# Routed experts of one transformer block on one Trainium2 core: gathered rows of 192 words, scattered rows of 208 words, the residual rows and the block matrix loaded during routing

## The chip, the cores and the metric

The kernel runs on one core of one Trainium2 chip. The metric is the device time of one execution in microseconds (us), lower is better. All arithmetic that matters here is in float32, so a word is 4 bytes.

## What is computed

Tokens h [2, 2048, 192] go through an embedding, an attention layer (12 heads, causal) and a routed feed-forward layer with 8 experts. The last layer is the one that the change touches. Cut to what matters:

```python
x     = layernorm(h)
probs = softmax(x @ Wg + bg)                    # 8 experts, the best one is used
comb  = one_hot(argmax(probs)) * max(probs)
hid   = gelu(x @ W1[e] + b1[e])                 # 192 -> 768
y     = hid @ W2[e] + b2[e]                     # 768 -> 192
ffn   = y * comb
v     = clip(ffn @ Wv + bv, -3, 3)              # one number per token
mask  = sigmoid(x @ Wm + bm) >= its 204th largest in the sequence
gr, gi = diagonal of the inverse of (tridiagonal(v) - i)     # over the sequence
feats = clip(stack([gr, gi]) * mask, -10, 10)
out   = h + ffn + bk_scale * (feats @ Wo + bo)
```

## The kernel before, in words

There are 4096 tokens, 32 tiles of 128. After the attention, `mix_and_norm` makes h and x = layernorm(h) for four tiles at a time (a quad, 8 of them), and SyncE (the queue SP) stores them to a DRAM tensor `x_rows`, one row per token, so that rows can be gathered later. A row has 448 words: x (columns 0 to 191), the last 64 words of x once more (columns 192 to 255), and h in columns 256 to 447. In the code these are the stores at L815 (h, out of the tile `H`), L817 and L818 (x, out of the tile `VALL`, called XN2 there), and three small ones each for the padding rows.

The function `tail` has three stages.

1. Routing (about 920 to 955 us). VectorE (DVE) and TensorE (PE) work out which expert each token goes to. The tokens are sorted by expert into 39 slots of 128 places; every slot has one expert. `source_rows` holds for each slot the rows of `x_rows` to gather and `slot_rows` the rows of `y_rows` to scatter to. SP meanwhile loads the first four slots' weights (`weights(0)` to `weights(3)`, L1080) and the scores of all tokens (L1099, L1100), which DVE later compares.

2. The expert stage (961 to 1197 us), one pass per slot s:
   - GpSimd (POOL) gathers 128 rows of `x_rows` into `xs` (L1136, an indirect DMA; four buffers),
   - PE transposes them (`turn`, L1167 and L1168) into PSUM, and DVE copies both halves to `xs_t` in one instruction (`tile`, L1326). The second half holds 64 features twice, in partitions 0 to 63 and 64 to 127, since the second part of the up projection takes its weights from either half of the partitions,
   - PE multiplies by W1 (`up`, L1176 and L1179), ScalarE applies gelu (L1233), PE multiplies by W2 (`down`, L1188),
   - DVE makes the row to scatter (`rows_out`, L1333 to L1343): it adds b2, forms v, and writes h + top_p * y and v into `ys`, a row of 193 words. h comes with the gathered row,
   - POOL scatters the 128 rows to `y_rows` (L1157) and then issues the gather of slot s + 4,
   - SP loads the expert's weights of slot s + 4 (1251 KB, four buffers) when b2 of slot s has been added,
   - DVE also compares one tile of scores with all scores of its sequence (`count_above`, L935), in 32 of the 39 slots.

   The order on each engine is fixed by the program. PE runs `up(s+1)`, `turn(s+2)`, `down(s)`; DVE runs `tile(s+2)`, `rows_out(s)`, `count_above(s-4)`; POOL runs scatter s, gather s + 4.

3. The end (1197 to 1258 us). SP reads the v column of `y_rows` back, DVE runs the two recurrences, PE transposes the features, and 12 matrix products (L1221, 65 x 128 by 65 x 512) with the block matrix `blocks` (65 x 6144 words, stored in the tile `H`) give the feature term. DVE adds each to the rows read back from `y_rows` (L1414), and SP stores two results of 512 columns at a time (L1127). `blocks` is loaded in four pieces after the weights of slots 7, 11, 15 and 19 (L1106).

Three lines of the expert stage matter most, the waits ahead of a gather and the loop on POOL:

```python
                    if s >= DEEP:
                        pool.wait_ge(t_full, s - DEEP + 1)
                        pool.wait_ge(y_ready, s - DEEP + 1)
...
                for s in range(SLOTS):
                    pool.wait_ge(y_ready, s + 1)
                    pool.indirect_dma_start(io["y_rows"][:, :], bass.IndirectOffsetOnAxis(index[:, s:s + 1], 0), ys[:, s % 2, :], None).then_inc(y_out[s % 2], 16)
                    if s + DEEP < SLOTS:
                        gather(s + DEEP)
```

Of the kernel before, what the change touches and what calls it, by code (L numbers as in the profile page):

```python
# [12 lines left out]
P = 128  # L13
# [750 lines left out]
def mix_and_norm(nc, io, mem, new_sem):  # L764

    H, AO, XN2, PSB, ident, LG = mem["H"], mem["AO"], mem["VALL"], mem["PSB"], mem["ident"], mem["LG"]
    with ExitStack() as ctx:
# [23 lines left out]
        with nc.Block() as block:  # L791
            @block.sync
            def _(sp):
# [11 lines left out]
                for first, n in ((0, PAD), (PAD + S, 2 * PAD), (B * BROWS - PAD, PAD)):  # L805
                    sp.dma_start(io["x_rows"][first:first + n, 0:D], XN2[0:n, 0, :]).then_inc(mem["x_stored"], 16)
                    sp.dma_start(io["x_rows"][first:first + n, D:2 * P], XN2[0:n, 0, P:D]).then_inc(mem["x_stored"], 16)
                    sp.dma_start(io["x_rows"][first:first + n, 2 * P:2 * P + D], XN2[0:n, 0, :]).then_inc(mem["x_stored"], 16)
                for q in range(NQ):
# [146 lines left out]
W_AT = {7 + 4 * n: n for n in range(4)}  # L956
WPARTS = 6


def tail(nc, io, mem, new_sem, out):  # L960


    H, Y, PSB, ident, LG = mem["H"], mem["AO"], mem["PSB"], mem["ident"], mem["LG"]
    top_p, score, rank = mem["top_p"], mem["score"], mem["rank"]
    logits, z = LG[:, 0:NT, 0:E], LG[:, 0:NT, E]
    with ExitStack() as ctx:
# [66 lines left out]
        blocks_in, win_in = new_sem("blocks_in"), new_sem("windows_in")  # L1033
# [3 lines left out]
        feat_full, row_ready, stored = new_sem("feats_full"), new_sem("row_ready"), new_sem("stored")  # L1037
# [32 lines left out]
        with nc.Block() as block:  # L1070
            @block.sync
            def _(sp):
# [16 lines left out]
                sp.dma_start(pot[:, PAD + S:PAD + S + PAD], edge[:, 1, :]).then_inc(edge_out, 16)  # L1089
                sp.wait_ge(table_ready, 1)  # L1090
# [40 lines left out]
            def _(pool):  # L1131
                def gather(s):
                    if s >= DEEP:
                        pool.wait_ge(t_full, s - DEEP + 1)
                        pool.wait_ge(y_ready, s - DEEP + 1)
# [14 lines left out]
                pool.wait_ge(mem["x_stored"], 16 * (3 * NQ + 9))  # L1150
# [11 lines left out]
            def _(pe):  # L1162
                def turn(s):
                    pe.wait_ge(x_in[s % DEEP], 16 * (s // DEEP) + 16)
                    if s >= 2:
                        pe.wait_ge(t_ready, s - 1)
                    pe.transpose(tbank(s)[:, 0:P], xs[:, s % DEEP, 0:P], ident[:, :])  # L1167
                    pe.transpose(tbank(s)[:, P:2 * P], xs[:, s % DEEP, P:2 * P], ident[:, :]).then_inc(t_full, 1)  # L1168

                def up(s):  # L1170
                    pe.wait_ge(w_in[s % DEEP], 16 * (s // DEEP) + 16)
                    pe.wait_ge(t_ready, s + 1)
# [44 lines left out]
                pe.wait_ge(blocks_in, 64)  # L1217
# [22 lines left out]
            def _(dve):  # L1240
# [72 lines left out]

                k.on(dve.memset(state[:, 0:2, :, :, :], 0.0))
# [7 lines left out]
                def tile(s):  # L1322
# [3 lines left out]
                    dve.tensor_copy(xt[:, s % 2, :, :].rearrange("p a t -> p (a t)"), tbank(s)).then_inc(t_ready, 1)  # L1326

                def rows_out(s):
# [9 lines left out]
                    if s >= 2:  # L1338
# [4 lines left out]
                    dve.scalar_tensor_tensor(out=ys[:, s % 2, 0:D], in0=yb[:, s % 2, :], scalar=tp[:, s:s + 1], in1=xs[:, s % DEEP, 2 * P:2 * P + D],  # L1343
                                             op0=ALU.mult, op1=ALU.add).then_inc(y_ready, 1)
# [178 lines left out]
```

## Time and profile before

| | us |
|---|---|
| median of 3 runs | 1264.12 |
| lowest and highest of the runs | 1263.96, 1265.89 |
| the profiled execution, whole | 1259.94 |
| its span, first to last instruction | 1258.2 |
| PE busy | 1007.8 |
| DVE busy | 868.3 |
| ScalarE busy | 558.4 |
| POOL busy | 304.9 |

The profiled execution is one more run than the three; its time is 4.2 us below their median. The span is what the trace covers, so 1.7 us of the execution lie outside it. PE's mean granted clock over the span is 0.861 of full speed. An engine's busy time is summed over stages with different limits; the change touches the stages from about 840 us on.

### The profile page before, as it was taken

How to read it: one execution, taken by the hardware profiler on the slowest of the kernel's cores; microseconds unless marked ns; L12 is line 12 of the kernel's file. 1: busy time of each engine (PE TensorE's matmuls, PEld its weight loads, DVE VectorE, ACT ScalarE, POOL GpSimd, SP SyncE). 2: the span in 40 equal slices, each digit the busy share in tenths (PEclk: the TensorE clock that was granted, in tenths of full speed). 3: DMA queues.
4: the chain of work that ended last, by engine and by line, in shares of the span. 5: the costliest groups of instructions: out<-in, count | busy, mean ns of one | idle time of the engine just before them, and what ended most of it. 6: DMA issues, size and time to landing. Idle time of an engine off the chain costs nothing. (4 is left out here: it accounts for less than half of the span.)

```text
span 1258.2 us, 19354 instructions
## 1 busy us (share of the span) xinstructions
PE 1007.8 (80%) x7041; PEld 530.6 (42%) x7041; DVE 868.3 (69%) x1965; ACT 558.4 (44%) x827; POOL 304.9 (24%) x361
## 2 busy tenths in 40 slices
PE   3988899888888888888888899678737777787806
PEld 2773222322322232232222223167737676777802
DVE  3868867898888989888778876133361467667754
ACT  6121434465675667567446788623211223222300
POOL 6531222112411341331351001200011233333300
PEclk9885857898998999999789999976756989999955
DMA  6430102001220221122031000012235889988642
GB/s 146 111 97 34 33 32 76 29 20 48 74 68 1 67 75 48 46 71 72 2 120 33 2 1 2 6 50 88 66 124 194 259 265 282 285 263 278 209 109 100
DMA packets 92099, 122.20 MB, mean 97 GB/s; under 512 B 21529, under 2 KB 81422, under 8 KB 91626
## 3 DMA queue, kind: packets, MB, share of 16 engines
q1 hardware_dynamic: 86106, 105.08, 27.0%
q0 software_dynamic: 5904, 15.95, 4.4%
q8 instruction: 54, 0.88, 0.3%
q14 instruction: 35, 0.29, 0.1%
HBM read 93.56 MB, written 27.43 MB: 96 GB/s over the span
## 5 line engine op out<-in xcount | busy, mean ns | idle before, releaser
L732 DVE TENSOR_REDUCE piece_max<-PSB 128x1 f32<-128x512 f32 (+2 forms) x960 | 519.5, 602 | 95.6 <-PE PSB L650 57.0
L705 ACT ACTIVATE probs<-PSB 128x1024 f32<-128x1024 f32 x480 | 414.4, 896 | 269.2 <-PE PSB L670 266.2
L650 PE MATMUL PSB<-KT,QT 48*128 48x512 f16 (+2 forms) x960 | 305.7, 382 | 66.3 <-DVE piece_max L732 51.7
L670 PE MATMUL PSB<-QT,KT 50*128 50x512 f16 x960 | 288.6, 371 | 6.5 <-ACT probs L705 6.0
L686 PE MATMUL PSB<-probs,VG 128*32 128x512 f32 (+3 forms) x1920 | 243.8, 582 | 0.3 <-POOL probs L627 0.3
L650 PEld LDWEIGHTS PSB<-KT,QT 48*128 48x128 f16 x960 | 78.0, 96 | 339.7 <-DVE piece_max L732 270.9
L627 POOL TENSOR_SCALAR_AFFINE_SELECT probs<-probs 128x512 f32<-128x512 f32 x96 | 61.1, 636 | 402.6 <-ACT probs L705 402.6
L1233 ACT ACTIVATE hidden<-PSB,expert_w 128x128 f32<-128x128 f32 x234 | 64.8, 376 | 204.4 <-PE PSB L1179 204.4
L670 PEld LDWEIGHTS PSB<-QT,KT 50*128 50x128 f16 x960 | 77.3, 96 | 49.9 <-ACT probs L705 45.1
L1188 PE MATMUL PSB<-expert_w,hidden 128*128 128x192 f32 x468 | 87.7, 339 | 0.0
L653 PE MATMUL PSB<-masks,mask_rows 64*128 64x128 bf16 x384 | 86.2, 234 | 0.0
L1188 PEld LDWEIGHTS PSB<-expert_w,hidden 128*128 128x128 f32 x468 | 80.3, 200 | 0.1
L1157 POOL DMA_INDIRECT y_rows<-ys,slot_rows x39 | 38.5, 987 | 154.3 <-DVE ys L1343 154.3
L935 DVE TENSOR_SCALAR_CACHE_REDUCE above<-score_all,score 128x2048 f32<-128x2048 f32 x32 | 74.9, 2340 | 0.0
L654 PE MATMUL PSB<-masks,mask_rows 64*128 64x64 bf16 x384 | 74.4, 199 | 0.0
L686 PEld LDWEIGHTS PSB<-probs,VG 128*32 128x32 f32 x1920 | 39.5, 111 | 58.5 <-issue 43.2
L1176 PE MATMUL PSB<-xs_t,expert_w 128*128 128x128 f32 x468 | 60.4, 280 | 0.0
L1176 PEld LDWEIGHTS PSB<-xs_t,expert_w 128*128 128x128 f32 x468 | 58.3, 195 | 1.4 <-issue 1.3
L600 POOL TENSOR_TENSOR x_sin<-x_turned,rope 128x512 f32<-128x512 f32 x20 | 25.4, 1270 | 137.4 <-DVE x_turned L729 137.4
L1167 PE MATMUL PSB<-ident,xs 128*128 128x128 f32 x39 | 13.4, 343 | 52.5 <-DMA xs<-x_rows,source_rows 47.4
L1333 DVE TENSOR_TENSOR ys_biased<-PSB,expert_w 128x192 f32<-128x192 f32 x39 | 13.9, 358 | 52.9 <-PE PSB L1188 52.9
L654 PEld LDWEIGHTS PSB<-masks,mask_rows 64*128 64x128 bf16 x384 | 39.4, 104 | 20.4 <-issue 5.0
(247 smaller groups left out, 1170.8 us busy)
## 6 DMA issues: line engine op xcount, KB each, us to landing
expert_w<-in_experts SPq DMA_DIRECT2D x39, 1251.0 KB, 8.7
rope<-in_rope SPq DMA_DIRECT2D x24, 512.0 KB, 3.3
parts<-rotated_split SPq DMA_DIRECT2D x48, 256.0 KB, 2.3
QT<-parts SPq DMA_DIRECT2D x144, 32.0 KB, 1.8
KT<-parts SPq DMA_DIRECT2D x144, 32.0 KB, 1.8
x_rows<-H SPq DMA_DIRECT2D x8, 384.0 KB, 3.5
x_rows<-VALL SPq DMA_DIRECT2D x8, 384.0 KB, 2.7
AO<-y_rows SPq DMA_DIRECT2D x4, 768.0 KB, 7.5
```

Source lines behind the costliest of these rows:

```text
L627: pool.affine_select(out=diag, in_=diag, compare_op=ALU.is_ge, fill=0.0, base=0, pattern=[[0, GH], [1, P]], channel_multiplier=-1).then_in ...
L650: mm = pe.matmul(bank[:, 0:w], QT[at, r % 2, pr, q0:q0 + P], KT[at, r % 2, pr, k0:k0 + w], start=True, stop=kc != c)
L653: pe.matmul(bank[:, w - P:w], mem["mask_rows"][at, 0, :], mem["masks"][at, 0, :], start=False, stop=False)
L654: mm = pe.matmul(bank[:, w - 64:w], mem["mask_rows"][at, 1, :], mem["masks"][at, 1, 64:P], start=False, stop=True)
L670: mm = pe.matmul(sbank(pr)[:, par, q0:CH], KT[at, r % 2, pr, j * P:(j + 1) * P], QT[at, r % 2, pr, c * CH + q0:(c + 1) * CH], start=True, ...
L686: mm = pe.matmul(obank[32 * h:32 * h + 32, q0:CH], VG[:, r % 2, j, h, :], probs[:, step % NBUF, h, q0:CH], start=j == 0, stop=j == CT * (c ...
L705: act.activation(probs[:, step % NBUF, 2 * pr:2 * pr + 2, q0:CH], sbank(pr)[:, :, q0:CH], ACT.Exp, scale=1.0 / HD ** 0.5).then_inc(p_full, 1)
L732: dve.tensor_reduce(tops[:, h * CT + qt, kc:kc + 1], ring(item)[:, 0:piece_width(c, qt, kc)], AX.X, ALU.max).then_inc(ring_free, 1)
L935: dve.tensor_scalar(above[:, :], mem["score_all"][:, b, :], mem["score2"][:, b, j:j + 1], None, ALU.is_gt, ALU.add, accum_out=mem["rank"][ ...
L1176: pe.matmul(hchunk(s, m), w1a(s, m), xt[:, s % 2, 0, :], start=m < 2, stop=False, skip_group_check=True)
L1188: mm = pe.matmul(ybank(s), hid[:, s % 2, m, :], w2(s, m), start=m == 0, stop=m == HC - 1)
L1233: act.activation(hid[:, s % 2, m, :], hchunk(s, m), ACT.Gelu_apprx_tanh, bias=w[:, s % DEEP, ATB1 + m:ATB1 + m + 1]).then_inc(act_done, 1)
```

## The change

Five edits.

- A row of `x_rows` has 192 words (768 bytes) in place of 448 (1792 bytes). h goes to a DRAM tensor of its own, `h_rows`, with a semaphore of its own. Of three stores per quad two are left, and of nine for the padding three. `xs` shrinks with it.
- `turn` transposes 64 columns in its second instruction, and DVE doubles them: three copies per slot in place of one (128 x 128, 64 x 128, 64 x 128).
- `rows_out` multiplies by top_p and no longer adds h, so the gather's wait for `y_ready` goes. A row of `y_rows` has 208 words (832 bytes) in place of 193 (772); the 15 words behind v are set to zero once.
- `h_rows` is read into `VALL` (called H2) and `blocks` into `H`, by SP at the start of the tail, ahead of the first weights. The four loads of `blocks` during the expert stage go.
- At the end DVE adds H2 in a second instruction for each of the 12 results, one result behind the first.

```diff
@@ mix_and_norm, SyncE
                 for first, n in ((0, PAD), (PAD + S, 2 * PAD), (B * BROWS - PAD, PAD)):
                     sp.dma_start(io["x_rows"][first:first + n, 0:D], XN2[0:n, 0, :]).then_inc(mem["x_stored"], 16)
-                    sp.dma_start(io["x_rows"][first:first + n, D:2 * P], XN2[0:n, 0, P:D]).then_inc(mem["x_stored"], 16)
-                    sp.dma_start(io["x_rows"][first:first + n, 2 * P:2 * P + D], XN2[0:n, 0, :]).then_inc(mem["x_stored"], 16)
...
-                    sp.dma_start(io["x_rows"][here, 2 * P:2 * P + D].rearrange("(t p) d -> p t d", p=P), H[:, at, :]).then_inc(mem["x_stored"], 16)
+                    sp.dma_start(io["h_rows"][here, :].rearrange("(t p) d -> p t d", p=P), H[:, at, :]).then_inc(mem["h_stored"], 16)
                     sp.wait_ge(xq_kept, q + 1 + START)
                     sp.dma_start(io["x_rows"][here, 0:D].rearrange("(t p) d -> p t d", p=P), XN2[:, at, :]).then_inc(mem["x_stored"], 16)
-                    sp.dma_start(io["x_rows"][here, D:2 * P].rearrange("(t p) d -> p t d", p=P), XN2[:, at, P:D]).then_inc(mem["x_stored"], 16)
@@ tail, tiles
-        xs = sb("xs", [P, DEEP, 2 * P + D])
+        xs = sb("xs", [P, DEEP, D])
-        yb, ys = sb("ys_biased", [P, 2, D]), sb("ys", [P, 2, D + 1])
+        yb, ys = sb("ys_biased", [P, 2, D]), sb("ys", [P, 2, YROW])
@@ tail, SyncE
                 sp.dma_start(pot[:, PAD + S:PAD + S + PAD], edge[:, 1, :]).then_inc(edge_out, 16)
+                sp.wait_ge(mem["x_stored"], 16 * (NQ + 3))
+                sp.wait_ge(mem["h_stored"], 16 * NQ)
+                for n in range(4):
+                    b, part = divmod(n, 2)
+                    sp.dma_start(H2[:, 8 * n:8 * n + 8, :], token_rows("h_rows", b)[:, 8 * part:8 * part + 8, :]).then_inc(h_in, 16)
+                sp.dma_start(blocks, io["feature_blocks"]).then_inc(blocks_in, 16)
                 sp.wait_ge(table_ready, 1)
                 weights(0)
...
-                sp.wait_ge(mem["x_stored"], 16 * (3 * NQ + 9))
                 for s in range(DEEP, SLOTS):
                     weights(s)
-                    if s in W_AT:
-                        cols = slice(W_AT[s] * NT * D // 4, (W_AT[s] + 1) * NT * D // 4)
-                        sp.dma_start(blocks[:, cols], io["feature_blocks"][:, cols]).then_inc(blocks_in, 16)
@@ tail, GpSimd
                         pool.wait_ge(t_full, s - DEEP + 1)
-                        pool.wait_ge(y_ready, s - DEEP + 1)
@@ tail, TensorE
                     pe.transpose(tbank(s)[:, 0:P], xs[:, s % DEEP, 0:P], ident[:, :])
-                    pe.transpose(tbank(s)[:, P:2 * P], xs[:, s % DEEP, P:2 * P], ident[:, :]).then_inc(t_full, 1)
+                    pe.transpose(tbank(s)[0:D1, P:2 * P], xs[:, s % DEEP, P:D], ident[:, :]).then_inc(t_full, 1)
...
                 for n in range(OUTS):
                     if n >= 7:
-                        pe.wait_ge(row_ready, n - 6)
+                        pe.wait_ge(drained, n - 6)
@@ tail, VectorE
+                k.on(dve.memset(ys[:, :, D + 1:YROW], 0.0))
...
-                    dve.tensor_copy(xt[:, s % 2, :, :].rearrange("p a t -> p (a t)"), tbank(s)).then_inc(t_ready, 1)
+                    dve.tensor_copy(xt[:, s % 2, 0, :], tbank(s)[:, 0:P]).then_inc(t_ready, 1)
+                    dve.tensor_copy(xt[0:D1, s % 2, 1, :], tbank(s)[0:D1, P:2 * P]).then_inc(t_ready, 1)
+                    dve.tensor_copy(xt[D1:P, s % 2, 1, :], tbank(s)[0:D1, P:2 * P]).then_inc(t_ready, 1)
...
-                    dve.scalar_tensor_tensor(out=ys[:, s % 2, 0:D], in0=yb[:, s % 2, :], scalar=tp[:, s:s + 1], in1=xs[:, s % DEEP, 2 * P:2 * P + D],
-                                             op0=ALU.mult, op1=ALU.add).then_inc(y_ready, 1)
+                    dve.tensor_scalar(ys[:, s % 2, 0:D], yb[:, s % 2, :], tp[:, s:s + 1], None, ALU.mult).then_inc(y_ready, 1)
...
-                for n in range(OUTS):
-                    dve.wait_ge(feat_full, n + 1)
-                    dve.wait_ge(y_in[n // 3], 16)
-                    at = slice(512 * n, 512 * n + 512)
-                    dve.tensor_tensor(flat[:, at], PSB[:, n % 7, :], flat[:, at], ALU.add).then_inc(row_ready, 1)
+                h2 = H2[:, :, :].rearrange("p t d -> p (t d)")
+                dve.wait_ge(h_in, 64)
+                for n in range(OUTS + 1):
+                    if n < OUTS:
+                        dve.wait_ge(feat_full, n + 1)
+                        dve.wait_ge(y_in[n // 3], 16)
+                        at = slice(512 * n, 512 * n + 512)
+                        dve.tensor_tensor(flat[:, at], PSB[:, n % 7, :], flat[:, at], ALU.add).then_inc(drained, 1)
+                    if n:
+                        dve.wait_ge(drained, n)
+                        at = slice(512 * n - 512, 512 * n)
+                        dve.tensor_tensor(flat[:, at], flat[:, at], h2[:, at], ALU.add).then_inc(row_ready, 1)
```

Where the change moves instructions, the orders of the engines show it. The words in brackets are the semaphores that an instruction waits for. First SyncE's queue at the start of the tail, before the change, from the first weights to the first load of `blocks`:

```order
L1080 DMA expert_w<-in_experts 128x6x417 [waits table_ready]
...
L1094 DMA score_rows<-score_rows_sb 32x128 [waits sT_ready]
...
L1099 DMA score_all<-score_rows 128x2048 [waits score_out]
L1099 DMA score_all<-score_rows 128x2048
L1100 DMA score<-score_rows 128x2x16
...
L1106 DMA H<-in_feature_blocks 65x1536
```

The same queue with the change:

```order
L1091 DMA VALL<-h_rows 128x1536 [waits h_stored,x_stored]
L1091 DMA VALL<-h_rows 128x1536 x3
L1092 DMA H<-in_feature_blocks 65x6144
...
L1097 DMA score_rows<-score_rows_sb 32x128 [waits sT_ready]
...
L1102 DMA score_all<-score_rows 128x2048 [waits score_out]
L1102 DMA score_all<-score_rows 128x2048
L1103 DMA score<-score_rows 128x2x16
```

Five loads now stand ahead of the first weights, and no load of the block matrix stands between the later weights.

Second, GpSimd's order in the expert stage before (scatter of slot 0, gather of slot 4, scatter of slot 1, gather of slot 5):

```order
L1157 DMA y_rows<-ys,slot_rows 9216x193 [waits y_ready,index_ready]
L1136 DMA xs<-x_rows,source_rows 128x448 [waits y_ready,xs_t_full]
L1157 DMA y_rows<-ys,slot_rows 9216x193 [waits y_ready]
L1136 DMA xs<-x_rows,source_rows 128x448 [waits y_ready,xs_t_full]
```

And with the change:

```order
L1155 DMA y_rows<-ys,slot_rows 9216x208 [waits y_ready,index_ready]
L1134 DMA xs<-x_rows,source_rows 128x192 [waits xs_t_full]
L1155 DMA y_rows<-ys,slot_rows 9216x208 [waits y_ready]
L1134 DMA xs<-x_rows,source_rows 128x192 [waits xs_t_full]
```

Nothing is moved: each gather still stands behind the scatter of four slots before it, and that scatter waits for `y_ready`.

Third, VectorE at the very end with the change, from the next to last result on:

```order
L1417 TENSOR_TENSOR AO<-PSB,AO 128x512 [waits y_in3,feats_full]
L1421 TENSOR_TENSOR AO<-AO,VALL 128x512 [waits feats_drained]
L1417 TENSOR_TENSOR AO<-PSB,AO 128x512 [waits y_in3,feats_full]
L1421 TENSOR_TENSOR AO<-AO,VALL 128x512 [waits feats_drained] x2
```

Before, only the first kind (then L1414) stood there, so two additions now follow the last one out of PSUM.

## Rows read from the trace of the kernel before

**Rows 1.** Stretches: us from the start, length, each engine's busy time, PEclk, DMA share, GB/s.
```profile
core 0: us, PE busy (x) PEld busy (x) DVE busy (x) ACT busy (x) POOL busy (x), PEclk, DMA share, GB/s
925.00:930.00 5.00, 0.92 (x3) 0.15 (x1) 3.87 (x15) 0.00 (x0) 0.00 (x0) 0.50 0.00 0
935.00:940.00 5.00, 0.00 (x0) 0.00 (x0) 4.96 (x4) 0.00 (x0) 2.28 (x1) 0.50 1.01 352
961.20:1081.66 120.46, 94.36 (x736) 87.46 (x736) 66.02 (x155) 31.55 (x114) 33.46 (x35) 0.94 0.81 244
1081.66:1185.91 104.25, 84.83 (x686) 78.81 (x685) 76.60 (x163) 30.50 (x111) 36.17 (x37) 0.98 0.88 279
```
**Rows 2.** The tile xs: instructions with min/median/max ns and first and last start.
```profile
L1167 PE MATMUL PSB<-ident,xs x39: 327/328/477, 961.2 to 1185.9; 128*128 128x128 f32 x39
DMA to landing us min/median/max: 3.7/5.8/9.3
```
**Rows 3.** The chain that ended last, one loop of it: start us, us, what.
```profile
1099.22 0.33 PE PSB L1167
...
1099.66 1.97 PE PSB L1188 x12
...
1101.65 0.37 DVE ys_biased L1333
...
1103.64 0.99 POOL y_rows L1157
...
1104.93 5.64 DMA xs<-x_rows,source_rows
...
1110.61 0.33 PE PSB L1167
```
**Rows 4.** The same chain, the gathers near a load of blocks.
```profile
991.37 8.57 DMA xs<-x_rows,source_rows
...
1000.42 3.65 PE PSB L1188 x12
...
1017.50 9.27 DMA xs<-x_rows,source_rows
...
1039.15 7.12 DMA xs<-x_rows,source_rows
...
1069.11 7.98 DMA xs<-x_rows,source_rows
```
**Rows 5.** SyncE's issues in order of time, the first weights and the loads of blocks.
```profile
924.10 0.26 SPq L1089 DMA_DIRECT2D potential<-edge  x1
933.34 1.62 SPq L1080 DMA_DIRECT2D expert_w<-in_experts  x2
...
989.04 0.56 SPq L1106 DMA_DIRECT2D H<-in_feature_blocks  x1
...
1015.18 0.55 SPq L1106 DMA_DIRECT2D H<-in_feature_blocks  x1
```
**Rows 6.** The embedding's gathers of 192-word rows (tile tok_i), issue to landing.
```profile
DMA to landing us min/median/max: 3.3/3.8/6.7
```
**Rows 7.** VectorE's groups by shape, 920 to 1259 us: busy us, mean ns.
```profile
L1326 DVE COPY xs_t<-PSB 128x256 f32<-128x256 f32 x39 | 16.5, 422 | 33.8 <-PE PSB L1168 33.7
L1343 DVE SCALAR_TENSOR_TENSOR ys<-ys_biased,slot_top_p,xs 128x192 f32<-128x192 f32 x39 | 16.4, 420 | 1.4
L1414 DVE TENSOR_TENSOR AO<-PSB,AO 128x512 f32<-128x512 f32 x12 | 8.3, 692 | 13.3 <-PE PSB L1221 13.3
L1304 DVE TENSOR_TENSOR AO<-lines,line_f 128x512 f32<-128x512 f32 x8 | 4.9, 677 | 0.0
L1409 DVE COPY gT<-PSB 65x128 f32<-65x128 f32 x1 | 0.3, 288 | 0.6 <-PE PSB L1215 0.6
```
**Rows 8.** The chain at the end: start us, us, what.
```profile
1233.58 20.86 PE PSB L1221 x24
1254.46 0.69 DVE AO L1414
```

More of the change, by code:

```diff
@@ L955 @@
 OUTS = NT * D // 512
-W_AT = {7 + 4 * n: n for n in range(4)}
 WPARTS = 6
+YROW = 208
 def tail(nc, io, mem, new_sem, out):
-    H, Y, PSB, ident, LG = mem["H"], mem["AO"], mem["PSB"], mem["ident"], mem["LG"]
+    H, H2, Y, PSB, ident, LG = mem["H"], mem["VALL"], mem["AO"], mem["PSB"], mem["ident"], mem["LG"]
     top_p, score, rank = mem["top_p"], mem["score"], mem["rank"]
@@ L1032, in tail @@
         biased, y_ready = new_sem("y_biased"), new_sem("y_ready")
-        blocks_in, win_in = new_sem("blocks_in"), new_sem("windows_in")
+        h_in, blocks_in, win_in = new_sem("h_in"), new_sem("blocks_in"), new_sem("windows_in")
         y_in = [new_sem(f"y_in{n}") for n in range(4)]
@@ L1036, in tail @@
         g_ready, gT_full, gT_ready = new_sem("g_ready"), new_sem("gT_full"), new_sem("gT_ready")
-        feat_full, row_ready, stored = new_sem("feats_full"), new_sem("row_ready"), new_sem("stored")
+        feat_full, drained, row_ready, stored = new_sem("feats_full"), new_sem("feats_drained"), new_sem("row_ready"), new_sem("stored")
         ranks, totals, st = PSB[:, 0, 0:NT * E].rearrange("p (t e) -> p t e", e=E), PSB[:, 1, 0:NT * E].rearrange("p (t e) -> p t e", e=E), PSB[:, 2, 0:P]
@@ L1149, in _ @@
                 pool.tensor_tensor(sends[:, :, 1, :], in_slot[:, :, :], top_p[:, :].unsqueeze(2).broadcast_to([P, NT, SLOTS]), ALU.mult).then_inc(top_sent, 1)
-                pool.wait_ge(mem["x_stored"], 16 * (3 * NQ + 9))
+                pool.wait_ge(mem["x_stored"], 16 * (NQ + 3))
                 pool.wait_ge(source_ready, 1)
@@ L1165, in turn @@
                     if s >= 2:
-                        pe.wait_ge(t_ready, s - 1)
+                        pe.wait_ge(t_ready, 3 * s - 3)
                     pe.transpose(tbank(s)[:, 0:P], xs[:, s % DEEP, 0:P], ident[:, :])
-                    pe.transpose(tbank(s)[:, P:2 * P], xs[:, s % DEEP, P:2 * P], ident[:, :]).then_inc(t_full, 1)
+                    pe.transpose(tbank(s)[0:D1, P:2 * P], xs[:, s % DEEP, P:D], ident[:, :]).then_inc(t_full, 1)
                 def up(s):
                     pe.wait_ge(w_in[s % DEEP], 16 * (s // DEEP) + 16)
-                    pe.wait_ge(t_ready, s + 1)
+                    pe.wait_ge(t_ready, 3 * s + 3)
                     if s >= 2:
@@ L1216, in _ @@
                 pe.wait_ge(gT_ready, 1)
-                pe.wait_ge(blocks_in, 64)
+                pe.wait_ge(blocks_in, 16)
                 for n in range(OUTS):
                     if n >= 7:
-                        pe.wait_ge(row_ready, n - 6)
+                        pe.wait_ge(drained, n - 6)
                     pe.matmul(PSB[:, n % 7, :], gT[:, :], blocks[:, 512 * n:512 * n + 512], start=True, stop=True).then_inc(feat_full, 1)
@@ L1423, in new_sem @@
             return c.enter_context(nc.semaphore(name))
-        for name, shape, dt in (("x_rows", [B * BROWS, 2 * P + D], fp32), ("y_rows", [(B * BROWS + SLOTS * P), D + 1], fp32),
+        for name, shape, dt in (("x_rows", [B * BROWS, D], fp32), ("y_rows", [(B * BROWS + SLOTS * P), YROW], fp32), ("h_rows", [B * BROWS, D], fp32),
                                 ("score_rows", [B, S], fp32), ("potential", [B * BROWS, 1], fp32),
@@ L1451, in lm_tower @@
         mem["score2"] = sb("score2", [P, B, TB])
-        mem["x_stored"] = new_sem("x_stored")
+        mem["x_stored"], mem["h_stored"] = new_sem("x_stored"), new_sem("h_stored")
         mix_and_norm(nc, io, mem, new_sem)
```

## The prediction, made before the changed kernel had run

> **What bounds the kernel now.** I looked first at the stretches of the tail, then at the tile `xs`, then at the chain that ended last. The expert stage runs from the first transpose at 961.2 to the last at 1185.9 us [rows 2], 38 slot steps in 224.7 us, 5.91 us each. In its second part, 18 slots from 1081.66 on, a slot takes 104.25 / 18 = 5.79 us, while PE is busy 84.83 / 18 = 4.71 us, DVE 76.60 / 18 = 4.26 us and the 16 DMA engines 0.88 of the time [rows 1]. So no compute engine fills a slot; the reader should see that DMA comes nearest.
>
> The chain says how DMA holds the stage. It is a loop over two slots [rows 3]: transpose of slot s + 2, `down(s)`, the DVE work of slot s, the scatter on POOL, the gather of s + 4, and then the transpose of s + 4. From 1099.22 to the gather's issue at 1104.93 are 5.71 us of work, and the gather takes 5.64 us to land; the loop closes at 1110.61, 11.39 us for two slots. Over all 39 gathers the landing is 3.7 at best, 5.8 in the median, 9.3 at worst [rows 2]. The landing time of the gather is therefore half of the loop, and each us that it loses comes back once per two slots. There are 35 gathers inside the loop, so about 17 loops.
>
> Four links of the chain are longer than the rest: 8.57, 9.27, 7.12 and 7.98 us [rows 4]. Two of them began 2.3 us behind a load of `blocks` (989.04 and 991.37, 1015.18 and 1017.50) [rows 4, 5]; the other two loads stand in the same relation to the other two, one of them issued while the gather was on its way. Waiting also lowers PE's clock: the 12 `down` matmuls behind the first of them took 3.65 us, against 1.97 in an ordinary loop [rows 3, 4].
>
> **The change, part by part.** The sum is made against the profiled execution's 1259.94 us.
>
> *The loads of `blocks` leave the expert stage.* Excess over the median landing: 2.8 + 3.5 + 1.3 + 2.2 = 9.8 us, and 1.7 us for the slow `down`. All of it is on the chain. **Minus 11.5**; if some of that excess has another cause, minus 8.
>
> *A gathered row shrinks from 1792 to 768 bytes.* The gather moves 229 KB before and 98 KB after. What its landing becomes is not in the trace of this stage. Below it is bounded by the embedding's gathers of rows of just this size on less loaded engines: 3.8 us median [rows 6], 2.0 us less. Above it is bounded by no gain, 5.8 us, should the weights' traffic alone set it. At the 279 GB/s of the stretch [rows 1] the bytes alone are 0.82 us before and 0.35 after, 0.47 less. The other 1.5 us of the distance to 3.8 is contention with the weights; the gather has fewer turns to wait for, and I let a fifth to a quarter of it go, 0.35. The scattered rows grow by 8% on the same queue, 8 KB or 0.03 us, which I leave in the rounding. I take 0.8 us, nearer to the ceiling than to the embedding's row, since the weights (1251 KB per slot) stay and a faster loop loads the engines more per us. 17 loops by 0.8: **minus 13.5**. The ends are 0 and 17 x 2.0 = 34. At 0.8 a slot takes (11.58 - 0.8) / 2 = 5.4 us, at 2.0 it takes 4.8, which is just above PE's 4.71, so the low end is also where PE takes over.
>
> *The wait for `y_ready` ahead of a gather goes.* Nothing: the gather still stands behind the scatter of slot s on POOL, and that scatter waits for the same value. No gather is issued earlier by this edit.
>
> *DVE per slot.* Two copies more. The nearest row is a copy of 65 x 128 out of PSUM at 0.288 us, the copy that goes took 0.422 [rows 7]. Three of them standing alone would be 0.86; issued back to back they overlap in part, and I take 0.7, so 0.3 more. The multiplication alone instead of multiply and add saves perhaps 0.05 of 0.420. DVE comes to 4.5 us per slot, under 5.4. The copies run while PE does `down` (1.97 us), which covers 0.7. Costed at nothing; without the cover (a late DVE) it would be 0.3 x 39 = 12 us.
>
> *PE's second transpose* halves its output and is not the longer part. Nothing.
>
> *Stores of `x_rows` and `h_rows`.* One store less per quad on SP, in a stage that waits for computation. The padding of `ys` is one small memset while the first gathers are under way. Nothing for both.
>
> *The loads ahead of the first weights.* h is 3.15 MB, `blocks` 65 x 24,576 bytes = 1.60 MB, together 4.75 MB. SP is free after 924.1 and issues the first weights at 933.3 [rows 5]; in between the DMA engines move nothing [rows 1]. At the 352 GB/s that the weights reach there [rows 1] the new loads take 13.5 us, to about 938, and the four weights and the scores, 5.1 + 2.1 MB, shift by some 5 us behind them. Weights 0 are then in at about 942, and the first `up` is at 962. What may suffer is the first gather, issued at 955.27 among the last of the scores. **Plus 0.5**, between 0 and 3.
>
> *The end.* PE's 24 passes take 20.86 us, 1.74 per result [rows 8]. DVE adds 0.69 per result, and now a second addition; the nearest row for one of 512 columns is 0.677, or 0.61 apart when in a row (4.9 us for 8) [rows 7]. 0.69 + 0.63 is under 1.74, so ten of them hide. Behind the last result two remain, since the addition for result 10 stands behind the one out of PSUM for result 11: **plus 1.2**.
>
> Sum: -11.5 - 13.5 + 0.5 + 1.2 = -23.3, which gives 1236.6 for such an execution. The median of the runs is 4.2 us over the profiled one, so I forecast **1240.8**.
>
> **The rivals.**
>
> *A. The queue empties and the gather lands as in the embedding.* Less traffic shortens queues more than in proportion. For it: the landing varies from 3.7 to 9.3, a sign of queueing. Against it: the weights stay. Landing 3.9 to 4.4, 1.7 us less per loop, minus 29; sum -39, 1225.
>
> *B. The landing is mostly fixed and the bytes hardly matter.* For it: the embedding's gathers took 3.8 us even with small rows. Then only the loads of `blocks` count: -11.5 + 1.7 = -9.8, and with up to 0.3 us per loop (5 us) -15. That is 1249 to 1254. The Trainium skill ("DMA: Bandwidth & Descriptors", section "Anatomy of one DMA — SWDGE (gpsimd) path") gives a fixed part of about 2.0 us and bytes over 436 GB/s. By that rule 131 KB fewer save an estimated 0.30 us a gather, 5 us in all, and the sum would be -15 in place of -23. The rule's whole time for the old gather would be 2.5 us, and the trace shows 5.8, so its fixed part at least doesn't describe a loaded stage.
>
> *C. The first weights come late.* The five new loads stand ahead of them in SP's queue. The first `up` at about 962 needs weights 0, so it is late once the 4.75 MB take over 962 - 924 - 4 = 34 us, under 140 GB/s. To use up the whole 23 us they would have to take some 57 us, 83 GB/s; at 75 GB/s, 63 us, the kernel comes to 1270, slower than before. For it: `blocks` has only 65 rows, and so may not spread over all engines. Against it: the stretch in which the weights run alone shows 352 GB/s.
>
> *D. The transfers are hidden anyway.* If the gather's landing on the chain is only where an equal wait for weights would show next, removing bytes moves the wait and not the end: within 2 us of 1264. Against it: no wait of PE for weights is on the chain in this stage, and 4.7 us of PE per slot is 1.1 under the slot.
>
> **How the numbers follow.** Forecast 60%, A 17%, B 15%, D 3%, C 5%. A measurement of this kernel can tell about 0.2%, 2.5 us, from no change. Faster by more than that: the forecast, A and B, 0.92. Within it: D, 0.03. Slower: C, 0.05. The forecast's own range is 1230 to 1248 (0.4 to 1.3 us per loop). The range of 8 in 10 reaches down past the middle of A and up through B: 1221 to 1255.
>
> **What would show it.** Right: the gather's landing falls to about 5.0 us in the median, none of the chain's gathers is over 8, the slot step is near 5.4 us and the last transpose comes about 24 us earlier; DVE's part of a slot rises by some 0.25 us and the end is 1.2 us longer. B would show landings still at 5.5 and more, and slots of 5.7. A would show landings near 4 and PE busy for 9 tenths of the stage. C would show the first `up` far behind 962. The forecast is wrong as a whole if the loop no longer runs through the gather but through weights or DVE, with slots still at 5.8.

## The result, and the profile after

| | before | changed |
|---|---|---|
| median of the runs, us | 1265.01 (4 runs) | 1252.56 (4 runs) |
| lowest, highest | 1263.96, 1272.72 | 1248.30, 1255.23 |
| profiled execution, whole | 1259.94 | 1255.23 |
| its span | 1258.2 | 1253.1 |

The ratio of the runs is 0.9885 with a 95% interval of 0.9837 to 0.9934, about 14.5 us less; it leaves out runs over 1.5% above the fastest of their kernel, which count as a slower state, and is not the quotient of the medians, which are 12.5 us apart. Six more runs of the changed kernel, beside 23 of the kernel before, gave 0.9872 (0.9808 to 0.9935). The direction was forecast, and the time lies inside the range of 8 in 10 (1221 to 1255), near its upper end and past the forecast's own 1230 to 1248; the gain is some 9 us smaller than the sum said. What the profile says about that has three parts.

First, the tile `xs` of the changed kernel, in the columns of [rows 2] (xcount: min/median/max ns, first and last start):

```profile
L1165 PE MATMUL PSB<-ident,xs x39: 327/328/476, 974.2 to 1179.9; 128*128 128x128 f32 x39
DMA to landing us min/median/max: 3.9/4.3/6.1
```

The expert stage, from the first transpose to the last, takes 205.7 us in place of 224.7, 5.41 per slot step (5.4 was forecast). No gather takes over 6.9 us on the chain; the longest was 9.27 before [rows 4]. But the first transpose comes at 974.2 and not at 961.2: 13 of the 19 us that the stage gained had been lost by then.

Second, the loop in the chain that ended last, which answers to [rows 3]:

```profile
1159.33 0.33 PE PSB L1165
...
1159.77 1.98 PE PSB L1186 x12
...
1161.77 0.37 DVE ys_biased L1334
...
1163.66 0.99 POOL y_rows L1155
...
1164.95 5.41 DMA xs<-x_rows,source_rows
...
1170.41 0.33 PE PSB L1165
```

It is the same loop: 5.62 us from transpose to gather issue (5.71 before) and 5.41 for the gather. The bytes of the gather fell to less than half, and its landing in this one loop by only some 4%. Over the chain's gathers it fell by 11%: there were 18 of 6.12 us in the mean before, and there are 13 of 5.46 now. The row of the tile `xs` seems to say more, a median that fell from 5.8 to 4.3. It must not be read so: the trace of the changed kernel lacks some of the events that tell of a landing, and the row counts only the gathers of a buffer whose events are all there, here 10 of the 39, where it counted all 39 before. Of the 36 gathers whose own 16 events are all on record, the median is 5.4 us.

Third, the end and the start of the tail. The end of the chain answers to [rows 8]:

```profile
1227.32 20.86 PE PSB L1219 x24
1248.18 0.02 issue
1248.20 0.69 DVE AO L1417
1248.89 0.60 DVE AO L1421
1249.49 0.60 DVEq L1067
```

Behind the last product stand 0.69 us of the old addition and two new ones of 0.60 (the last row carries the second one's time). SyncE's issues at the start of the tail answer to [rows 5]:

```profile
937.01 2.00 SPq L1091 DMA_DIRECT2D VALL<-h_rows  x4
939.06 0.41 SPq L1092 DMA_DIRECT2D H<-in_feature_blocks  x1
945.87 1.59 SPq L1077 DMA_DIRECT2D expert_w<-in_experts  x2
```

The first instruction of the routing on VectorE begins at 932.8 here and at 920.3 before, and from there to the first transpose are 41.4 us, against 40.9. So the 4.75 MB ahead of the first weights cost next to nothing, and the end costs about 1 us, as forecast. The 12.5 us were lost before the tail began, in stages whose compute the change doesn't touch. Ten of them were lost in `mix_and_norm`, from its first projection to the tail; the first row is of the kernel before, the second of the changed kernel (length, busy times, then PEclk, DMA share, GB/s):

```profile
823.00:920.30 97.30, 77.03 (x376) 70.51 (x376) 31.71 (x113) 28.65 (x53) 8.14 (x9) 0.69 0.26 78
```

```profile
825.50:932.80 107.30, 87.55 (x376) 79.12 (x376) 31.75 (x112) 28.64 (x53) 8.09 (x8) 0.60 0.19 60
```

The stage is 10.0 us longer, and TensorE is busy 10.5 us longer for the same 376 matmuls, at a mean granted clock of 0.60 in place of 0.69 (0.50 is the lower of its two levels, 1.2 GHz; 1.00 the upper, 2.4 GHz). VectorE and ScalarE did the same work in the same time, and the DMA engines were busy for 0.26 and 0.19 of it. Whether the new stores do this, or whether it falls out differently each time, was the first thing to settle.

### The profile page after: what moved, and what is told of

The parts are those of the page before. It is cut to its first block and busy times, and to the rows that moved or that the text cites. A ratio compares the mean times of both kernels' runs of the same rounds, so it can differ in the third digit from the quotient of the medians.

```text
span 1253.1 us, 19398 instructions
## 1 busy us (share of the span) xinstructions
PE 1017.3 (81%) x7041; PEld 535.0 (43%) x7041; DVE 884.4 (71%) x2056; ACT 558.4 (45%) x827; POOL 304.2 (24%) x361
## 5 line engine op out<-in xcount | busy, mean ns | idle before, releaser
L670 PEld LDWEIGHTS PSB<-QT,KT 50*128 50x128 f16 x960 | 77.4, 96 | 51.1 <-ACT probs L705 44.9
L909 DVE TENSOR_TENSOR H<-H,PSB 128x768 f32 x8 | 7.6, 954 | 63.1 <-PE PSB L842 63.1
L1134 POOL DMA_INDIRECT xs<-x_rows,source_rows x39 | 38.0, 974 | 28.6 <-DVE source_rows L1307 17.0
```

The costliest lines, as they stand in the source:

```text
L670: mm = pe.matmul(sbank(pr)[:, par, q0:CH], KT[at, r % 2, pr, j * P:(j + 1) * P], QT[at, r % 2, pr, c * CH + q0:(c + 1) * CH], start=True, ...
```

## The experiments

One table carries most readings. Every row is one profiled execution: when the tail began (first instruction of the routing on VectorE), the expert stage from first to last transpose, what follows the last transpose, the number of gathers on the chain and their mean landing (with the one ahead of the first transpose), and the median of the runs. Two profiles of the same kernel show how far a stage repeats: within 4 us.

| kernel | tail begins | expert stage | after it | gathers on the chain, mean | median of runs |
|---|---|---|---|---|---|
| before | 920.3 | 224.7 | 72.3 | 18, 6.12 | 1265.0 (4) |
| changed | 932.8 | 205.7 | 73.2 | 13, 5.46 | 1252.6 (4) |
| before_again | 921.0 | 221.1 | 72.0 | 16, 5.85 | 1264.2 (10) |
| again (changed) | 934.1 | 202.8 | 73.3 | 14, 5.39 | 1250.7 (6) |
| blocks_early | 922.8 | 216.9 | 72.3 | 18, 5.66 | 1258.2 (12) |
| before_208 | 920.4 | 216.5 | 72.2 | 15, 6.06 | 1260.3 (10) |
| wide_gather | 917.5 | 212.7 | 73.3 | 17, 5.55 | 1252.8 (12) |
| rows_193 | 922.6 | 212.9 | 73.3 | 15, 5.87 | 1253.5 (4) |
| rows_193_again | 922.2 | 214.2 | 73.6 | 17, 5.82 | 1253.4 (10) |
| rows_256 | 924.6 | 209.7 | 73.6 | 18, 5.33 | 1253.5 (10) |
| gather_first | 932.9 | 184.1 | 73.8 | 1, 6.06 | 1233.6 (6) |
| gather_first_wide | 928.4 | 193.7 | 73.3 | 1, 7.27 | 1233.1 (4) |
| gather_first_dup | 923.4 | 187.2 | 73.3 | 1, 6.22 | 1226.8 (4) |
| gather_first_end | 929.3 | 181.5 | 72.7 | 1, 6.02 | 1230.6 (6) |

### The changed kernel again, and the kernel before again

No edit in either.

> The changed kernel unaltered, to see how its stages vary from one execution to the next. Theory G (the gain is all in the expert stage; the 12.5 us lost ahead of the tail in the first profile are TensorE's granted clock in mix_and_norm, which falls out differently from run to run): the expert stage, first to last transpose, again takes 204 to 209 us; the tail begins anywhere between 918 and 933 us; the median of the runs stays near 1252 with a spread of 6 us or more. Theory S (the new stores of h_rows and x_rows slow mix_and_norm by themselves): the tail begins at 930 or later again, and the runs lie within 3 us of 1252.

> The kernel before unaltered, for a second profile of its stages and more runs. Theory G (what lies ahead of the tail varies with TensorE's granted clock and not with the kernel): the tail may begin anywhere between 917 and 935 us; the expert stage takes 220 to 228 us. Theory S (the new stores of h_rows and x_rows make the stage ahead of the tail longer): the tail begins at 917 to 923 us again, as in the three profiles of kernels with the old stores.

```profile
L1165 PE MATMUL PSB<-ident,xs x39: 327/329/476, 975.5 to 1178.3; 128*128 128x128 f32 x39
DMA to landing us min/median/max: 4.7/5.6/6.4
```

That is `xs` of the repeated changed kernel: the stage took 202.8 us with a median landing of 5.6 us, where the first profile had 205.7 with 4.3. The stage was 1.2 us shorter than the band that was expected. The medians are of two small samples: the row counts 9 of the 39 gathers here, those of one buffer, and 10 of another buffer in the first profile. Of the 36 gathers that have all their events in each of the two traces, the medians are 5.4 and 5.3 us; in the two profiles of before they are 5.8 and 5.7. The 10 runs of the changed kernel spread from 1243 to 1264 and the 65 runs of before, taken beside all these kernels, from 1255 to 1284 with a median of 1268.0. The first three runs of before lay within 2 us of each other by chance. The 10 runs of before_again, set against the 13 of the same kernel beside them, gave a ratio of 0.9971 (0.9934 to 1.0008): whole runs of one kernel can differ by that much.

The tail began at 934.1 in the repeated changed kernel, as theory S expected and 1.1 us past the end of theory G's band, but the runs spread by 20 us, against S; before_again, with 921.0, fits both. The later kernels decide: rows_193, rows_193_again and rows_256 have the new stores and began their tail at 922.6, 922.2 and 924.6, gather_first_wide has the old ones and began at 928.4. So the new stores do not by themselves make 12 us. What goes with the length of the stage, in all 14 profiles, is TensorE's granted clock in it. The stage `mix_and_norm` alone, from its first projection to the tail, took between 97.2 and 97.7 us in six of the 14 profiles, with both kinds of stores among them, at a mean clock of 0.69 to 0.71; in five it took 101.4 to 103.7 us at 0.63 to 0.65, and in three, all with new stores, 107.3 to 108.0 at 0.59 to 0.60. Some 6 us of difference in the mean between old stores (921.7 over six) and new ones (928.4 over seven, without gather_first_dup, whose stores are three per quad) remain; nearly all of it, 820.9 against 826.5, is there already before the first projection, that is in the attention, which no edit touches. There too the clock goes with it: 0.87 in the mean up to the first projection in the profile that reached it last (836.8), 0.88 in the next (831.6), 0.89 or 0.90 in the twelve that reached it by 826.0. What makes the clock differ, and whether the difference between the kernels is chance, stays open.

### Only the loads of the block matrix moved

```diff
+                sp.wait_ge(mem["x_stored"], 16 * (3 * NQ + 9))
+                sp.dma_start(blocks, io["feature_blocks"]).then_inc(blocks_in, 16)
                 sp.wait_ge(table_ready, 1)
...
-                sp.wait_ge(mem["x_stored"], 16 * (3 * NQ + 9))
                 for s in range(DEEP, SLOTS):
                     weights(s)
-                    if s in W_AT:
...
```

> The kernel before with one part of the change: the block matrix is loaded whole, ahead of the first weights, and none of it during the expert stage. Theory G, by the prediction's term for these loads: 8 to 11.5 us less in the expert stage, so 213 to 217 us in place of 224.7, no gather on the chain over 8 us, median landing of a gather still 5.8. Rival H (those four long gathers were chance, not the loads): the expert stage stays at 222 to 226 us and gathers of 7 us and more still occur four times or more.

The stage took 216.9 us, at the edge of its band, 7.8 less than in the first profile of before and 6.0 less than the mean of its two. The four gathers of 7.1 to 9.3 us are gone, though one of 7.3 and one of 6.9 are left:

```profile
1058.80 6.91 DMA xs<-x_rows,source_rows
...
1124.03 7.30 DMA xs<-x_rows,source_rows
```

The other profiles with these loads say the same. In before_again it begins so:

```profile
1013.99 0.55 SPq L1106 DMA_DIRECT2D H<-in_feature_blocks  x1
```

```profile
1016.32 8.26 DMA xs<-x_rows,source_rows
```

Over before, before_again and before_208 the chain has nine gathers that were issued 2.3 us behind such a load, and they took 7.3 to 9.3 us; one more took 7.1 and had the load issued while it was on its way; no other gather of these three chains took over 6.9. The mechanism holds: a transfer of 390 KB that is issued just before a gather delays it. Its price is half of what was forecast by the mean of before, and 7.8 against the one profile that the band was made from. Part of that is which profile it was: before has four such gathers on its chain, before_again and before_208 have three each. That the rest of the excess was ordinary scatter is a reading, no run shows it, and 6.0 us from one profile of blocks_early is not far above the 4 us by which a stage repeats.

### Gathered rows of 448 words in the changed kernel

The changed kernel with the old stores and rows; `xs`, `x_rows` and the loads of H2 follow.

```diff
-        xs = sb("xs", [P, DEEP, D])
+        xs = sb("xs", [P, DEEP, 2 * P + D])
...
-                    sp.dma_start(H2[:, 8 * n:8 * n + 8, :], token_rows("h_rows", b)[:, 8 * part:8 * part + 8, :]).then_inc(h_in, 16)
+                    sp.dma_start(H2[:, 8 * n:8 * n + 8, :], token_rows("x_rows", b)[:, 8 * part:8 * part + 8, 2 * P:2 * P + D]).then_inc(h_in, 16)
```

> The changed kernel with rows of 448 words in x_rows again (h in columns 256 to 447, stored as before), gathered whole, though only the first 192 words are used; everything else as changed. Theory G (bytes of the gather set its landing): median landing back from 4.3 to 5.5 to 5.8 us, the expert stage 7 to 14 us longer than 205.7, so 213 to 220 us; with blocks_early this splits the 19 us of the expert stage in two. Rival F (the landing fell because the block loads and not the bytes went away): landing stays under 4.8 us and the expert stage at 206 to 209 us. Theory S expects the tail to begin near 920 us here, since the stores are the old ones.

The stage took 212.7 us, 8.4 more than the mean of the changed kernel's two profiles (204.3) and just short of the band that began at 213. The chain had 17 gathers where it had 13 and 14, of about the same length (5.55 us). So 131 KB less per slot are worth 8.4 us here, more by gathers leaving the chain than by shorter ones on it. The median landing is 5.7 us over the 38 gathers with all their events (the row counts 29 and says 5.6), within its band and 0.3 to 0.4 over the changed kernel's 5.4 and 5.3. The loads of `blocks` are gone here and the landing is long all the same, against rival F, and the stage's length says so too. The whole runs, with medians of 1252.8 and 1250.7, are too wide to show a difference of this size.

### Scattered rows of 193 words in the changed kernel, of 208 in the kernel before, and of 256

```diff
-YROW = 208
+YROW = D + 1
...
-                k.on(dve.memset(ys[:, :, D + 1:YROW], 0.0))
```

> The changed kernel with rows of 193 words in y_rows and no padding words. The prediction left the scattered rows in the rounding: expert stage 202 to 207 us as in the two profiles of the changed kernel, scatters landing in 5.8 to 6.4 us in the median. Rival R (rows of 832 bytes land faster than rows of 772 that start at odd places, and part of the gain is theirs): expert stage 209 us or more and scatters landing later than 6.5 us. Theory S: the tail begins at 930 us or later; theory G: anywhere between 917 and 935.

> rows_193 unaltered, since its one profile (expert stage 212.9 us against 205.7 and 202.8 for the changed kernel) went against the prediction, and two profiles of one kernel have differed by 3 to 4 us. Theory R (the length and start of a scattered row matter): expert stage 210 to 215 us again. Theory N (chance): 202 to 207 us.

Two profiles gave 212.9 and 214.2 us, 9.3 over the changed kernel's mean. The scatters themselves landed in 6.0 and 6.1 us in the mean, against 5.6 in both profiles of the changed kernel (of the scatters with all their events, 39 and 39, 37 and 37). In the median they took 6.4 and 6.5, short of the "later than 6.5" that R had expected. The gathers on the chain, which stand behind a scatter in GpSimd's queue, took 5.87 and 5.82 us against 5.43.

```profile
L1165 PE MATMUL PSB<-ident,xs x39: 327/328/477, 964.1 to 1177.0; 128*128 128x128 f32 x39
```

The other way round, the kernel before with this one part of the change:

```diff
+YROW = 208
...
-        yb, ys = sb("ys_biased", [P, 2, D]), sb("ys", [P, 2, D + 1])
+        yb, ys = sb("ys_biased", [P, 2, D]), sb("ys", [P, 2, YROW])
...
+                k.on(dve.memset(ys[:, :, D + 1:YROW], 0.0))
```

> The kernel before with rows of 208 words in y_rows (padding words zeroed once), nothing else. Theory R: the expert stage falls by 5 to 9 us from the 221 to 225 us of the two profiles of before, to 213 to 218 us. Theory N: 220 to 226 us, since 8% more bytes per scattered row change nothing that can be seen.

```profile
L1168 PE MATMUL PSB<-ident,xs x39: 327/328/467, 961.7 to 1178.2; 128*128 128x128 f32 x39
```

The stage took 216.5 us, 6.4 less than the mean of before, and the scatters 5.6 us in the mean against 6.0 and 5.8. The gathers on the chain were no shorter here (6.06 us against 5.99), but there were 15 in place of 18 and 16. So the same edit is worth 6 us from the one side and 9 from the other, and 8% more bytes per row made the stage shorter. Whole runs can't show it: their ratio is 0.9966 (0.9930 to 1.0002), and before_again, without any edit, had 0.9971.

The traces show one more thing that the edit goes with. From 10 us behind the first transpose to the last, the queue that carries the weights took 52.9 to 53.8 us of one DMA engine's time per MB in the five profiles with rows of 772 bytes (before, before_again, blocks_early and both of rows_193), and 51.1 to 52.1 in the five with longer rows and the same order on GpSimd (changed, again, wide_gather, before_208 and rows_256). GpSimd's own queue shows no such split (40.9 to 44.2 in the one group, 41.4 to 43.5 in the other). So beside scatters of 772 bytes the weights move some 3% more slowly; why is not shown.

And still longer rows, `YROW = 256` in the changed kernel:

> The changed kernel with rows of 256 words (1024 bytes) in y_rows in place of 208 (832 bytes). If it is the place where a row starts and ends that matters (R), these rows are as good: expert stage 202 to 208 us, or 2 us more for 24 KB per slot. If every byte on the queue counts as for the gather (8.4 us for 131 KB per slot), 1.5 us more than 204. Theory N: the same 204 to 207. A stage of 210 us or more would speak against R.

It gave 209.7 us: in between, 5.4 more than with 208 words for 24 KB more per slot, and 3.9 less than with 193. It lies outside the band by 1.7 us and short of the 210 that would have spoken against R. Length seems to be paid for, and something about rows of 772 bytes costs more than their length. The second half rests on 3.9 us against one profile of rows_256, no more than a stage's repeat; that 772 bytes are worse than 832 stands on more profiles. 832 and 1024 are multiples of 64 and 772 is not, but that where a row starts is the reason was only argued and not isolated: no run kept the length and moved the start alone. The medians of the whole runs, 1253.4 and 1253.5 for these kernels against 1250.7 and 1252.6 of the changed one, are too near each other to bear on it; the reading rests on the stage.

### The gather ahead of the scatter

In the changed kernel a gather has no need of the row of slot s any more, only its place in GpSimd's order holds it back:

```diff
                 for s in range(SLOTS):
+                    if s + DEEP < SLOTS:
+                        gather(s + DEEP)
                     pool.wait_ge(y_ready, s + 1)
                     pool.indirect_dma_start(io["y_rows"][:, :], bass.IndirectOffsetOnAxis(index[:, s:s + 1], 0), ys[:, s % 2, :], None).then_inc(y_out[s % 2], 16)
-                    if s + DEEP < SLOTS:
-                        gather(s + DEEP)
```

> The changed kernel with the gather of slot s + 4 issued ahead of the scatter of slot s on GpSimd, so that it no longer stands behind the wait for the row. Theory G (the loop over two slots runs through scatter, gather and transpose; the y_ready wait that was removed cost nothing because the scatter still holds the gather back): the gather leaves the chain, the expert stage falls by 15 to 25 us from 205.7 to 181 to 191 us, 4.75 to 5.0 us a slot, bound by TensorE and by the DMA engines, and the kernel to about 1230 to 1238 us. Rival W (the weights and the gathers together fill the DMA engines, so the wait only changes its name): the expert stage falls by less than 5 us, DMA share stays at 0.85 to 0.9, and TensorE waits for expert_w in place of xs.

```profile
974.30:1158.40 184.10, 176.23 (x1420) 159.63 (x1420) 150.00 (x393) 61.33 (x222) 68.75 (x71) 0.99 0.89 284
```

The stage fell to 184.1 us, 4.84 per slot step, with TensorE busy for 176.2 of it (the row's first number; in the changed kernel it was 178.1 of 205.7). The landing of a gather is now longer, 5.9 us in the median, and it no longer matters. The kernel's median is 1233.6 us, ratio to before 0.9740 (0.9678 to 0.9803). What TensorE waits for next are the weights:

```profile
PE PSB L1174 <- DMA expert_w<-in_experts: 6.2, 8, 1.6
PE PSB L1165 <- DMA xs<-x_rows,source_rows: 0.5, 1, 0.5
```

6.2 us in 8 waits, at most 1.6, against 0.5 for `xs`, where the changed kernel, also behind its first transpose, waited 18.2 us for `xs` in 17. So rival W names the next wait rightly, but it is small. Moving the gather is what uses the removed wait for `y_ready`, and together they are worth some 20 us; that the removal alone is worth nothing follows from the order on GpSimd, and no run put the wait back.

Three variants of it:

> Both edits of wide_gather (rows of 448 words gathered whole, old stores) and of gather_first (gather of s + 4 ahead of scatter s). Theory G (with the gather off the loop its bytes matter little): the expert stage 184 to 190 us, within 6 us of gather_first's 184.1. Rival W (then the DMA engines are the bound, and 131 KB more per slot at about 280 GB/s cost 0.47 us a slot): 198 to 203 us. Theory S: tail begins at 917 to 923 us.

With the wide rows of wide_gather the stage took 193.7 us, 9.6 more than 184.1, above theory G's 184 to 190 and under W's 198. Bytes cost as much here as with the gather on the loop (8.4). They can't do it through the loop now, since no gather behind the first is on the chain; the DMA engines are busy for 0.91 of the stage at 299 GB/s, and TensorE waits 11.8 us for weights in 9 waits, where gather_first had 6.2 in 8:

```profile
970.50:1164.20 193.70, 179.37 (x1421) 162.96 (x1421) 152.06 (x394) 61.33 (x222) 69.52 (x71) 0.97 0.91 299
```

> gather_first with rows of 256 words in x_rows (the last 64 features twice) and one copy of 128 x 256 per slot in place of three copies. In gather_first TensorE waits 0.1 us in every other slot for the copies, which stand behind count_above on VectorE. Theory G (where the gather no longer holds the loop, VectorE's two extra copies are on the path): expert stage 2 to 8 us shorter than 184.1, 176 to 182 us. Rival (33% more gathered bytes cost as much as the copies): 184 to 188 us.

With rows of 256 words and a single copy on VectorE (as at L1326 before, the features doubled by a store of 64 columns) the stage took 187.2 us: VectorE was 12.7 us less busy, 137.35 in place of 150.00, and no gain came of it: the 3.1 us more than gather_first lie in the rival's band, within the 4 us by which a stage repeats, and against theory G. The median of its 4 runs, 1226.8, is the lowest of all, with a tail that began at 923.4; whether it is faster than gather_first's 1233.6 these few runs can't tell.

> gather_first with VectorE's two additions at the end exchanged, so that the addition of H2 for result n - 1 stands ahead of the one out of PSUM for result n. Theory G: the expert stage 183 to 188 us as in gather_first, the stretch from the last transpose to the end 72.7 us in place of 73.3 to 73.8 (one addition of 0.60 us less behind the last result), the kernel near 1232 us, less than 0.1% from gather_first and not to be told from it by whole runs.

```diff
                 for n in range(OUTS + 1):
+                    if n:
+                        dve.wait_ge(drained, n)
...
                     if n < OUTS:
                         dve.wait_ge(feat_full, n + 1)
...
-                    if n:
-                        dve.wait_ge(drained, n)
...
```

What follows the last transpose took 72.7 us, as expected, against 73.2 to 73.8 in the kernels that kept the order; the kernel's median is 1230.6 us, ratio 0.9710 (0.9666 to 0.9753). The expert stage, which this edit doesn't touch, took 181.5 us, 1.5 under the band; with gather_first's 184.1 its mean is 182.8, or 21.5 us less than in the changed kernel.

## Why the prediction was right, and where it was off

- **Bound and loop.** Right. The chain is the same loop before and after, and taking the gather out of it was worth 20 us more. The slot steps were 5.41 and 5.34 us (5.4 was forecast) and no gather took over 6.9. The last transpose came 6.0 us earlier and not 24, for the reason under "Ahead of the tail".
- **Expert stage.** Forecast -11.5 - 13.5 = -25 us. Measured -19.0 in the pair of first profiles, -18.3 in the second pair, -18.6 in the mean (222.9 to 204.3). Its parts, undone or done alone: the loads of `blocks` 6.0 in place of 11.5 (under the lower bound of 8), the gathered bytes 8.4 in place of 13.5, and the scattered rows 6.4 to 9.3 in place of "left in the rounding". They add up to 21 to 24 us, some 2 to 5 more than the whole, so they overlap or carry the 4 us by which a stage repeats.
- **The term that failed** is "The scattered rows grow by 8% on the same queue, 8 KB or 0.03 us, which I leave in the rounding". It counted bytes and had the wrong sign: longer rows gained as much as either of the two named parts.
- **The loads of `blocks`** were over-priced: the excess over the median was taken whole from the one profile that had four such gathers on its chain, where two others have three.
- **The gathered bytes.** The landing was forecast to fall by 0.8 us to 5.0. In the mean over the chain it fell from 5.99 to 5.43, 0.56 us, with the other two edits in it, and in the median of the gathers with all their events by 0.4, from 5.8 and 5.7 to 5.4 and 5.3. That lies between rival B, the mostly fixed landing (up to 0.3), and the forecast, and B's signs, landings of 5.5 and more and slots of 5.7, did not come. That the gather takes part in every one of 17 loops did not hold either: the chain had 13 and 14 gathers in place of 18 and 16. B's own sum, 1249 to 1254, took in the measured 1252.6, but its parts (11.5 for the blocks, 0 to 5 for the bytes) are not those that the runs show.
- **The wait for `y_ready`.** Costed at nothing, by the order of GpSimd's queue; no run took it by itself, and gather_first shows that the order was what held the gather back.
- **DVE.** The three copies take 0.288, 0.273 and 0.285 us each and start 0.2 to 0.3 apart; the multiplication takes 0.320 for 0.420. VectorE was busy 0.2 us more per slot, hidden as said, even in gather_first.
- **The loads ahead of the first weights.** Forecast +0.5 us; the routing took 41.4 us in both profiles of the changed kernel against 40.9 and 41.3. Right, and rival C did not happen.
- **The end.** Forecast +1.2; measured 73.2 and 73.3 against 72.3 and 72.0, +1.1.
- **The total.** It came inside the range of 8 in 10 partly by luck, through an offset: the two named parts gained some 10 us less than forecast, and a part that was left out gained 6 to 9. The measured 1252.56 lies in rival B's 1249 to 1254, though B's account did not come true.
- **Ahead of the tail.** "Nothing" for the stores. The stage lengths sum to 18.6 - 0.3 - 1.1 = 17 us of gain, and the medians of all runs beside each other, 1268.0 of before and 1252.1 over the ten runs of the changed kernel, differ by 16. The two first profiles alone differ by 5 us, since one had its tail begin 12.5 us later. The prediction made its sum against one profiled execution and added 4.2 us to reach the median of three runs, without asking how far one execution lies from another. Its "about 0.2%" for what a measurement can tell was too fine as well: the intervals here reach 0.4 to 0.9% to either side.

## What to carry to other kernels

Take the landing time of a transfer from the chain, as a mean over the links it has there, and count the links. Before trusting a median over all transfers, ask how many of them it covers: here it was 39 in one profile and 10 and 9 in two others, and it moved by 1.3 us between two runs of one kernel where the fuller count moved by 0.1. When an edit removes the last reason for an operation to wait, look at what stands ahead of it on its own in-order queue, and move it; here that took 20 us off the stage, as much as the five edits had, without which it could not have been done. Where one kernel's runs spread by 20 us, compare stages between fixed points of the trace, at least two profiles of each, before adding or blaming a term.

## What the runs showed that was not expected

Scatters of 128 rows of 772 bytes slowed the expert stage by 6 to 9 us against rows of 832 bytes, read from two profiles against one in the kernel before and from two against two in the changed kernel, and rows of 1024 bytes lay in between. Beside those scatters the weights took some 3% more of the DMA engines' time per MB. The tail began anywhere between 917.5 and 934.1 us in 14 profiles, though no edit touches the computation ahead of it; the same 376 matmuls of `mix_and_norm` kept TensorE busy for 77.0 us in one profile at a granted clock of 0.69 and for 87.6 in another at 0.60.
